# Transposing five of eight ffn row blocks with VectorE and DRAM instead of TensorE

## The edit

Blocks 0 to 2 are transposed by TensorE as before. For blocks 3 to 7 VectorE writes the block with each 32x32 square transposed, SyncE stores it to DRAM (`blocked_y`) and reads it back in four loads that put the squares in their places, and ScalarE and VectorE split the landed tile instead of a PSUM bank. The five steps YT(3) to YT(7) leave TensorE's list, and the orders of VectorE, ScalarE and SyncE are rewritten around the new steps. The new tiles lie in memory that is free in the tail.

```diff
-    TAIL = [("LO", b) for b in range(6)] + [("YT", 0), ("LO", 6), ("LO", 7)]
-    for b in range(1, B):
-        TAIL += [("YT", b), ("F", b - 1)]
-    TAIL += [("F", B - 1)]
+    TURNED_ROWS = 3
+    TAIL = [("LO", b) for b in range(6)] + [("YT", 0), ("LO", 6), ("LO", 7), ("YT", 1), ("F", 0), ("YT", 2)]
+    TAIL += [("F", b) for b in range(1, B)]
...
         def y_target(b):
-            return [t[:, :, b * P:(b + 1) * P] for t in ctxT] + [
-                banks[tail.bank(("YT", b))][:, :].rearrange("p (c n) -> p c n", c=C)]
+            whole = banks[tail.bank(("YT", b))][:, :] if b < TURNED_ROWS else y_landing[b]
+            return [t[:, :, b * P:(b + 1) * P] for t in ctxT] + [whole.rearrange("p (c n) -> p c n", c=C)]
...
+            def store_y_blocks(b):
+                sp.wait_ge(y_blocked, b - TURNED_ROWS + 1)
+                sp.dma_start(blocked_y[b], y_blocks[b]).then_inc(y_blocks_stored[b % 2], 16)
+
+            def load_yT(b):
+
+                sp.wait_ge(y_blocks_stored[b % 2], 16 * ((b - TURNED_ROWS) // 2 + 1))
+                for j in range(4):
+                    sp.dma_start(y_landing[b][32 * j:32 * (j + 1), :].rearrange("p (c i q) -> p c i q", i=4, q=32),
+                                 blocked_y[b].rearrange("(i p) (c j q) -> j p c i q", p=32, j=4, q=32)[j]
+                                 ).then_inc(yT_landed[b], 16)
+
+            store_y_blocks(TURNED_ROWS)
+            for b in range(TURNED_ROWS + 1, B):
+                store_y_blocks(b)
+                load_yT(b - 1)
+            load_yT(B - 1)
             for b in range(B):
                 sp.wait_ge(finished, b + 1)
                 sp.dma_start(out[b], out_rows[b]).then_inc(out_landed, 16)
...
             def split_y_hi(b):
                 hi, _, bank = y_target(b)
-                act.wait_ge(bank_full, tail.done(("YT", b)))
+                if b < TURNED_ROWS:
+                    act.wait_ge(bank_full, tail.done(("YT", b)))
+                else:
+                    act.wait_ge(yT_landed[b], 64)
                 nc.scalar.activation(hi, bank, ACT.Copy).then_inc(y_hi_ready, 1)
...
             tail_rows(4)
-            split_y_hi(2)
             tail_std(6)
             tail_rows(5)
-            split_y_hi(3)
+            split_y_hi(2)
             tail_std(7)
             tail_rows(6)
-            split_y_hi(4)
             tail_rows(7)
-            for b in range(5, B):
+            for b in range(TURNED_ROWS, B):
                 split_y_hi(b)
...
+            def block_y(b):
+
+                dve.wait_ge(y_ready, b + 1)
+                if b < TURNED_ROWS + 4:
+
+                    dve.wait_ge(w_ready, epi_units.done(("TP", 1, 1)))
+                nc.vector.transpose(y_blocks[b], y_tile[b % 6]).then_inc(y_blocked, 1)
+
...
             split_y_lo(1)
+            block_y(3)
             tail_stats(6)
             tail_norm(5)
+            block_y(4)
             add_gated(7)
-            finish(0)
-            split_y_lo(2)
             tail_stats(7)
             tail_norm(6)
+            block_y(5)
+            tail_norm(7)
+            finish(0)
+            block_y(6)
+            block_y(7)
+            split_y_lo(2)
             finish(1)
             split_y_lo(3)
-            tail_norm(7)
             for b in range(2, B):
                 finish(b)
                 if b + 2 < B:
                     split_y_lo(b + 2)
```

More of the change, by code:

```diff
@@ L147, in flamingo_layer @@
     keys = nc.dram_tensor("keys", [H, P, B * P], F32, kind="Internal").ap()
+    blocked_y = nc.dram_tensor("blocked_y", [B, P, D], F32, kind="Internal").ap()
     blocked_x = nc.dram_tensor("blocked_x", [B, P, D], F32, kind="Internal").ap()
@@ L196, in flamingo_layer @@
             ("kept_area", [P, 2, 2, B * P], F32), ("scores_pad", [P, 2048], F32))
+        spare = layout(("spare", [P, 8, 2 * D], F32))[0]
         sb("overlaid", [P, 2 * 8192 + 4096 + 2048 + 1536 + 4096 + 2048], F32)
@@ L227, in flamingo_layer @@
         y_tile = [rows[:, 0, :], rows[:, 1, :]] + [scores_area[:, n, :] for n in range(4)]
+        y_blocks = dict(zip(range(TURNED_ROWS, B), [last_rows[:, 2, :], last_rows[:, 3, :]]
+                            + [weight_f32[:, n, :, :].rearrange("p c n -> p (c n)") for n in range(2)]
+                            + [spare[:, n, D:2 * D] for n in range(2)]))
+        y_landing = dict(zip(range(TURNED_ROWS, B), [spare[:, n, D:2 * D] for n in range(2, 8)]))
         mask_u8 = sb("mask_u8", [P, B, P], U8)
@@ L340, in flamingo_layer @@
         y_split = sem("y_split")
+        y_blocked = sem("y_blocked")
+        y_blocks_stored = [sem(f"y_blocks_stored{n}") for n in range(2)]
+        yT_landed = {b: sem(f"yT_landed{b}") for b in range(TURNED_ROWS, B)}
         finished = sem("finished")
```

## What the kernel has to compute

```python
def _layernorm(x, axis=-1, eps=1e-05):
    m = jnp.mean(x, axis=axis, keepdims=True)
    v = jnp.var(x, axis=axis, keepdims=True)
    return (x - m) / jnp.sqrt(v + eps)
...
    def _L0_ffn_ref(x, weight, weight_scale, bias):
...
        w_deq = (weight * weight_scale).astype(out_dtype)
        out = jnp.einsum('bsi,oi->bso', x, w_deq)
        out = out + bias.astype(out_dtype)
        return out.astype(out_dtype)
    x = x + jnp.tanh(g_xattn[0]) * _L0_xattn_ref(_layernorm(x, axis=-1), ctx_4096, mask_BxSxS2_bk0, L0_xattn_position_bias, L0_xattn_ln_weight, L0_xattn_w_q, L0_xattn_w_k, L0_xattn_w_v, L0_xattn_w_out)
    x = x + jnp.tanh(g_ffn[0]) * _L0_ffn_ref(_layernorm(x, axis=-1), L0_ffn_weight, L0_ffn_weight_scale, L0_ffn_bias)
    return x
```

## Where the time went without the edit

| what | value |
| --- | --- |
| median of 3 runs | 866.84 us (866.03 to 869.37) |
| the profiled execution's own time | 866.15 us |
| its span | 864.1 us |
| PE busy | 850.9 us (98%) |
| DVE busy | 619.4 us (72%) |
| ACT busy | 467.6 us (54%) |
| POOL busy | 651.9 us (75%) |
| transfers on the SyncE queue | 60.0% of 16 engines' span |

### Profiler output for the unedited kernel

How to read it: one execution, slowest core, us unless ns; L and a number is a source line. 1 busy time by engine, 2 the same in 40 slices (tenths; PEclk the granted TensorE clock), 3 DMA queues, 4 the chain that set the end, 5 groups by cost and what they waited for, 6 DMA issues and landing times.

```text
span 864.1 us, 17884 instructions
## 1 busy us (share of the span) xinstructions
PE 850.9 (98%) x4990; PEld 756.0 (87%) x4990; DVE 619.4 (72%) x1309; ACT 467.6 (54%) x1292; POOL 651.9 (75%) x602
## 2 busy tenths in 40 slices
PE   6999999999999999999999999999999999999998
PEld 5888888888989899998989898989898989989986
DVE  4797887767586867676857676675858676767783
ACT  4433443447555656465647474646556564647772
POOL 4787888869787868686877787878778686877690
PEclk9999999999999999999999999999999999999999
DMA  8679888766664746464646565655647474643502
GB/s 233 156 183 218 232 210 214 205 170 125 143 116 123 138 104 127 108 134 97 137 102 132 108 132 105 134 104 121 121 110 129 114 127 107 131 102 86 152 13 86
DMA packets 450157, 116.40 MB, mean 135 GB/s; under 512 B 419920, under 2 KB 424016, under 8 KB 450128
## 3 DMA queue, kind: packets, MB, share of 16 engines
q1 hardware_dynamic: 450128, 116.05, 60.0%
HBM read 78.78 MB, written 37.22 MB: 134 GB/s over the span
## 4 chain that ended last, share of the span: by engine, by line
PE 95%; POOL 1%; DVE 1%; SPq 1%; DMA 1%; issue 1%; ACT 0%; POOLq 0%; DVEq 0%
PE bank L1117 64%; PE bank L1219 17%; PE bank L1145 7%; PE bank L1146 7%; PE bank L1108 1%; DMA ctx_area<-in_ctx 1%; SPq L455 0%; POOL woT L649 0%; POOL pT L661 0%; SPq L473 0%; POOL scores_area L644 0%; ACT scores_area L865 0%; POOL wvT L649 0%; DVE found_max L1408 0%; DVE qT L1380 0%
## 5 line engine op out<-in xcount | busy, mean ns | idle before, releaser
L1117 PE MATMUL bank<-wvT,ctxT 128*128 128x256 f32 x1536 | 186.9, 283 | 0.0
L1117 PEld LDWEIGHTS bank<-wvT,ctxT 128*128 128x128 f32 x1536 | 185.5, 192 | 0.0
L1117 PE MATMUL bank<-xT,wqT 128*128 128x512 f32 x768 | 180.1, 390 | 0.3 <-POOL wqT L649 0.2
L1117 PEld LDWEIGHTS bank<-xT,wqT 128*128 128x128 f32 x768 | 143.1, 188 | 29.8 <-DVE attn_sum L1428 0.4
L1117 PE MATMUL bank<-woT,attnT 128*128 128x512 f32 x720 | 166.5, 390 | 0.0
L1117 PEld LDWEIGHTS bank<-woT,attnT 128*128 128x128 f32 x720 | 134.1, 188 | 27.1
L865 ACT ACTIVATE scores_area<-scores_area,neg_max 128x128 f32<-128x128 f32 x256 | 99.8, 391 | 47.0 <-DVE neg_max L1411 42.8
L1438 DVE STREAM_TRANSPOSE rows<-scores_area 128x512 f32<-128x512 f32 x62 | 41.9, 694 | 83.9 <-POOL scores_area L644 82.6
L702 POOL TENSOR_TENSOR kT<-kept_area,kT 128x512 fp32r<-128x512 f32 x64 | 81.7, 1300 | 23.0 <-ACT kT L913 23.0
L635 POOL TENSOR_TENSOR scores_area<-mask_add,pos 128x1024 f32<-128x1024 bf16 x32 | 69.7, 2177 | 23.8 <-DVE scores_area L1402 23.8
L655 POOL TENSOR_TENSOR attnT<-attn_sum,attnT 128x256 fp32r<-128x256 f32 x120 | 85.3, 747 | 0.0
(11 more groups left out here) (119 smaller groups left out, 1671.1 us busy)
## 6 DMA issues: line engine op xcount, KB each, us to landing
keys<-staged SPq DMA_DIRECT2D x64, 256.0 KB, 2.8
kept_area<-keys SPq DMA_DIRECT2D x32, 512.0 KB, 4.1
blocked_probs<-rows SPq DMA_DIRECT2D x62, 256.0 KB, 2.0
pT_f<-blocked_probs SPq DMA_DIRECT2D x248, 64.0 KB, 2.7
raw<-in_L_xattn_w_k SPq DMA_DIRECT2D x64, 128.0 KB, 3.4
raw<-in_L_xattn_w_q SPq DMA_DIRECT2D x64, 128.0 KB, 3.3
raw<-in_L_xattn_w_v SPq DMA_DIRECT2D x64, 128.0 KB, 3.1
raw<-in_L_xattn_w_out SPq DMA_DIRECT2D x128, 64.0 KB, 2.5
```

The source lines that it names most:

```text
L1117: last = nc.tensor.matmul(bank, stationary[s], moving[t], start=(m == 0), stop=(m == n - 1))
```

## A guess before measuring

TensorE was taken to bound the stage: about 3.5 us of waiting for the split of block 2, less 2.2 us of transposes saved, gave about +1.3 us on 866.84, a little more for the transfers: 868.4 us, range 865.8 to 871.2.

## On the chip

About level: a run takes 0.24% more time than it did.

The kernel after takes 868.86 us (median of 20 runs, 867.44 to 870.76) against 866.55 us for the kernel before (20 runs, 865.10 to 869.37): a ratio of 1.0024, 95% interval 1.0016 to 1.0031. That is 2.3 us slower, within half a per cent.

A forecast was written before the change was run, and what follows sets the result against it.

The forecast's parts named there:

- the loss that was forecast, +1.3 us: Whole tail: 3.5 us of TensorE waiting minus 2.2 us of transposes saved, added to a time before of 866.84 us.
- TensorE bounds the stage, and the five transposes are worth 5 x 0.44 = 2.2 us: Tail, first LO to last F step: TensorE runs without a gap; five transposes at 0.44 us each leave it, saving 2.20 us.
- The late split costs 3.5 us of idle TensorE: Before the ffn step of block 2: VectorE's split ends near 845.1, TensorE is free at 841.57 and waits about 3.5 us.
- The path through DRAM is hidden, with under 1 us to spare: Blocks 3 to 7: a tile every 3.1 us against 2.77 per ffn step; last could start at 858.1, TensorE arrives at 859.0.
- The feared landing of 3.8 us: DRAM path: transfers land in 3.8 instead of 2.7 us, TensorE waits a further 3 us, end 871.5 us; slower had chance 0.13.
- Without the delay the queue would set nearly the same end: Tail: without the wait before the ffn step of block 2, the DRAM transfer queue would set nearly the same end.
- The granted clock stays at 1.00: TensorE after the gap: no fall expected, as the earlier trace showed 1.00 when idle; a fall would cost similarly to 3 us.

## Review

### Why the prediction was right, and where it was off

Forecast were 868.4 us and no change beyond half a per cent; measured were 868.86 us and a ratio of 1.0024 (1.0016 to 1.0031). The main cause of the small loss: taking five transposes off TensorE was worth 2.35 us, but VectorE now makes the low part of row block 2 only after all five of its block transposes, and TensorE stands still for it, which costs 3.21 us. Behind that delay stands a second limit, the transfers: with the low part made early the kernel still took 868.12 us. In the profiled execution TensorE's clock fell in the idle time as well, which costs another 2.79 us there.

The costs of 2.35, 3.21 and 2.79 us come from one stretch, the first transpose of the tail to the last finish, in four profiles, one execution each. Where the DRAM path is left out, the columns of blocks 3 to 7 are in the wrong places.

| kernel | stretch, us | step |
| --- | --- | --- |
| before | 28.61 | |
| after, no DRAM path and the splits of blocks 2 and 3 early | 26.26 | five transposes off TensorE: -2.35 |
| after, no DRAM path, late split; clock stayed at 1.00 | 29.47 | TensorE idle before the ffn step of block 2: +3.21 |
| after | 32.26 | that step at half the clock: +2.79 |

The last row is the most costly case: of the 20 executions the profiled one had the lowest mean clock, 0.996. Two of the others had 0.997, seven had 0.998, which leaves about half as much time at the lower level as 0.996 (an estimate from the means), and ten had at least 0.999. So the stretch grew by 3.65 us in that execution, while the median time of all grew by 2.3. With the idle time filled by matmuls, which kept the clock up, the stretch was 1.30 us longer than before (29.91 against 28.61), and the kernel took 868.07 us (ratio 1.0021, 1.0010 to 1.0032). That is the loss that was forecast, +1.3 us. The other 1 us of the measured 2.3 is left for the clock and for time outside the profiled span, both of which the sum had at nothing; no run here parts them.

- **TensorE bounds the stage, and the five transposes are worth 5 x 0.44 = 2.2 us.** Right. With the late split and the transfers both out of the way, TensorE ran without a wait and the kernel took 863.69 us against 866.04 (ratio 0.9973, 0.9964 to 0.9982).
- **The late split costs 3.5 us of idle TensorE, more than the transposes give back.** Right in mechanism, slightly too large: VectorE started the low parts of blocks 1 and 2 at a distance of 7.5 us, where the kernel before had 3.2 us, and the idle time cost 3.21 us. It is independent of the transfers: with its stores to DRAM and loads left out, TensorE still idled 2.99 us in front of the same step, and the kernel took 869.65 us.
- **The path through DRAM is hidden, with under 1 us to spare.** Nearly. The prediction counted about 0.4 us for the issue of a store; in the stream of loads it took 0.62, so that a tile came every 3.33 us and not every 3.1. When the idle time was filled with matmuls, TensorE met the transfers and lost 29.91 - 29.47 = 0.44 us. In the profiled execution of the kernel after, the slow ffn step hid that. The feared landing of 3.8 us did not come: the 20 loads landed in 2.3 to 2.9 us.
- **Without the delay the queue would set nearly the same end.** Right. With the low part of block 2 made early, the idle time in front of its ffn step vanished and TensorE waited 1.53, 0.27, 0.45 and 0.35 us in front of the next four; the stretch took 29.93 us and the kernel 868.12 us (ratio 1.0024, 1.0013 to 1.0035). Two limits stand one behind the other, and removing the first uncovers the second.
- **The granted clock stays at 1.00, as it did before where TensorE idled.** This step failed. It was named as a way to a slower end, at about 3 us, but given little weight because the clock had read 1.00 in stretches before with little TensorE work. There are two such stretches in the kernel before: the last 3.8 us, behind its last matmul, and the first 12 us. In the first 12 us the reading was not sound, since the matmuls there ran slowly although the clock column says 1.00 (first the stretch from 8 to 12 us, the clock third from the right; then minimum, median and maximum in ns of the transposes in it, of the matmuls behind it, and of the same transposes in the tail):

```profile
8.00:12.00 4.00, 2.91 (x13) 2.51 (x14) 2.38 (x4) 2.25 (x5) 1.27 (x1) 1.00 1.00 345
L1108 PE MATMUL bank<-ident,ctx_area x15: 417/421/473, 9.0 to 12.4; 128*128 128x128 f32 x15
L1117 PE MATMUL bank<-ctxT,kw x3: 628/628/774, 12.7 to 13.7; 128*128 128x512 f32 x3
L1108 PE MATMUL bank<-ident,rows x16: 270/272/273, 831.8 to 854.5; 128*128 128x128 f32 x16
```

421 against 272 ns, and 628 as in the slow step after: TensorE ran there as at the lower level. That trace has no record of the clock before 14.2 us, and the column reads 1.00 where there is none. In the profiled execution of the kernel after, the clock fell to 0.50 in the idle time (3.0 us), a matmul took 628 instead of 389 ns, and the 72 matmuls of the last six ffn steps took 19.40 instead of 16.61 us. The transfers beside it are not the cause: with matmuls in the idle time and the same transfers, the matmuls took 389 ns. The Trainium skill, page "TensorE: Matmul & The Clock Gate", section "What's actually happening", says that the lower of the two clock levels is the default and that activity releases the higher one; this trace agrees with its 0.50 and 1.00. The same section says that how many matmuls run at the lower level at a kernel's start varies from run to run of one kernel. Here the fall in mid-kernel varies likewise: with the same order of work the mean clock was 0.998 or less in 10 of the 20 executions of the kernel after and in 4 of 5 without the DRAM path, and at least 0.999 in the rest, while it never was below 0.999 in the 44 executions of the kernel before that were run beside the variants, nor with the idle time filled or spread (12 executions each). The means don't show where in the span the clock was lower; one execution of each kernel was profiled. Within the kernel after, the 10 executions with the lower clock averaged 869.20 us, the others 868.58; that difference is too small beside the scatter to give the average cost.

What stays open: between the profiled span and the measured time lie 2.1 us in the kernel before, but 2.9 on average in the kernel after, 2.8 to 2.9 in the variants with the early split or without the DRAM path, and 2.3 with the idle time filled. This 0.8 us is a third of the measured difference. It is not the transfers (2.8 without them), nor the declaration of the added semaphores and the DRAM tensor (2.1 when these alone were added to the kernel before). Part of it may be only where the span ends: from the start of the last finish to the end of the span it is 3.70 us in the profile of the kernel before, 3.16 in that of the kernel after, and 3.18 to 3.27 in those with the early split or without the DRAM path. What it is was not found, and the prediction did not count it. That its sum came out within 0.5 us of the measured time is partly luck: it had a loss of 1.3 us and a little more where 2.3 were measured, on a time before of 866.84 us that 20 runs put at 866.55.

### What to carry to other kernels

Work taken off the bounding engine pays only if whatever now feeds that engine arrives in time: write down, for each step of the bounding engine, when its operand is ready in the new order of the other engines, and put the operand that is needed next ahead of work for later steps. Here one split placed behind block transposes that it did not need cost more (3.21 us) than five transposed blocks gave on TensorE (2.35), and a transfer path of 3.33 us a tile stood right behind it against steps of 2.77 us, so both would have had to go. Count a gap on TensorE like the one here (3.0 us) at more than its length, since in some executions the clock falls in it and the work that follows runs at about half the rate. And check a clock column that reads 1.00 against the duration of a matmul of known shape in the same stretch.

### What was not expected of the hardware

The clock's fall is a matter of the single execution: the same idle time of 2.99 us in front of the same step took the clock to 0.50 in the profile of the kernel after and left it at 1.00 in that of the kernel without the DRAM path; the mean clocks suggest both outcomes within each of the two kernels. Single waits of up to 1.53 us, in the kernel with the early split, left it at 1.00.

The issue time of a store of 256 KB from SyncE was 0.33 us in front of the loads and 0.62 us once it followed them, for transfers of the same size and row length. Their source tiles differ too, but the stores of the results point to the loads: from one tile, `raw`, a store of 256 KB was issued in 0.62 us right behind the last load (at 854.19 us) and in 0.33 us later (at 858.58 us).
